# A two-block graph network on one core: TensorE's order of transposes and input products within a pair of graphs

## The chip, the cores and the metric

The kernel runs on one core of one Trainium2 chip. The metric is the device time of one execution in microseconds, and the number compared is the median of several executions. Before the change that median is 465.73 us of 3 runs (465.19 to 466.4).

## The reference

Sixteen graphs of 512 nodes with 128 features go through two blocks. Cut to what matters:

```python
# block 0, per graph: X (512 x 128), adj (512 x 512)
adj_hat = adj + eye; d = sum(adj_hat, -1) ** -0.5
H = (d[:, None] * adj_hat * d[None, :]) @ X
x = layernorm(X + relu(H @ W.T + b))
# block 1
h      = relu(bn1(conv1d(x.T, conv1_w)))                # 1 tap
x_conv = relu(bn2(conv1d(h, conv2_w, pad=8)) + x.T).T   # 17 taps
s      = x @ w_se.T + b_se                              # 3 columns
A      = exp(-|s_n - s_m|^2)                            # 512 x 512
x_nmp  = A @ relu(x @ w_msg.T + b_msg)
gi = concat(x_conv, x_nmp) @ w_ih.T + b_ih;  gh = x @ w_hh.T + b_hh
r, z = sigmoid(gi_r + gh_r), sigmoid(gi_z + gh_z)
n    = tanh(gi_n + r * gh_n)
out  = layernorm(x + (1 - z) * n + z * x)
```

## The kernel before

The sixteen graphs are handled as eight pairs (graph 0 and graph 1 of a pair, `s` in the code). Each engine has its own program written out by hand, and its order is the order in which its instructions are queued; semaphores are the only link between engines. `pair_loop` runs `body(pair, ...)` for pair 0 (`first`), then a hardware loop over pairs 1 to 6 with two bodies in each turn, then pair 7 (`last`). The work is staged over two pairs: while the body of `pair` runs block 1's heavy products for `pair`, it also runs block 0 and the first steps of block 1 for `pair + 1`, and finishes the outputs of `pair - 1`.

Products whose operands need more precision than one pass gives are split into a high and a low half, three matmuls each (`split3`, L304 to L306). Within one body TensorE runs, in this order:

- `conv2` part 0; `dist_rows` (10 transposes, L358 and L360, into banks 4 to 6); `conv2` part 1; `distance` of graph 0 (L400); `conv2` part 2; `distance` of graph 1; `transpose_y1(pair - 1, 1)` (L443); `conv2` part 3. The 17 taps are folded into 5 parts, parts 1 to 4 of 24 or 27 matmuls of 256 columns.
- After a wait for the second exponential (`exp_ok`), `first_layer_in(pair + 1)` for both graphs: x @ W0, 16 passes of 128 columns (L312) into banks 4 and 5; then `conv2` part 4.
- `gather` of graph 0 (A @ messages, L407), `first_layer_adj` of both graphs of `pair + 1` (adjacency product, L321, 64 passes), `gather` of graph 1.
- The gates. For graph 0: R, Z (9 matmuls of 512 columns each), `transpose_x1(pair + 1, 0)` (4 transposes, L328), `gates_n` (9 matmuls). Then `conv1(pair + 1, 0)` (3 matmuls), `messages(pair + 1, 0)` (L348), `transpose_x1(pair + 1, 1)`. For graph 1: R, `conv1(pair + 1, 1)`, `messages(pair + 1, 1)`, Z, `gates_n`. Last `transpose_y1(pair, 0)`.

What hangs on the x1 transposes: ScalarE's `x1_norm` (L508) writes the normalized x1 (`x1N_ok`), TensorE transposes it, ScalarE's `x1_out` copies the bank to `x1T` and to the high half `x1h` (L531, L532), VectorE's `x1_lo` makes the low half `x1l` (L752), and `conv1` waits for both halves. `conv1` of graph 1 also waits for `h_ok` of graph 0. ScalarE's `conv1_out` (L540) turns conv1's bank into `hP` (`h_ok`), from which VectorE makes `far_signals` (L758, L759) and `b2_lo` (L771); then come `message_out(pair + 1, 0)` (L797, L799) and `x1_lo(pair + 1, 1)`, in this order.

ScalarE around the gates runs `gate_r_out(0)` (L617), `gate_z_out(0)` (L621), `x1_out(0)`, `x1_norm(1)`, `conv1_out(0)`, `new_state(0)` (L625), `b2_hi(0)`, `x1_out(1)`, `gate_r_out(1)`. VectorE runs `gate_r_out(0)` (L888), `x1_lo(0)`, `first_shift(1)` (L724), `state_factor(0)` (L902), `new_state_in(0)` (L893, L896), `far_signals(0)`, and so on. `first_shift(1)` waits for the reciprocal root that POOL makes in `first_rsqrt` (L1075), and `x1_norm(1)` waits for that shift.

In the middle of the body VectorE joins the products of conv2: `combine_mixed(0)` (L870 and L872, after part 3), `scale_in(pair + 1, 0)` (L729, which writes `yd`, the adjacency product's input, after `y_mm` and `dinv_ok`), `combine_mixed(1)` (L870 and L872, after part 4), `scale_in(pair + 1, 1)`. POOL's `first_layer_own` (L1086, L1088) starts from `yd`.

SyncE issues all loads and stores, in order: for the pair after, the degree matrix `adjN` of graph 0 (waits `deg_ok`), features `xT` (waits `y_mm`) and nodes `xN` (waits `x1_mm`) of both graphs, `adjN` of graph 1, and both `adjT` (wait `em_ok`); then the stores of the pair before.

Of the kernel before, what the change touches and what calls it, by code (L numbers as in the profile page):

```python
# [25 lines left out]
PAIRS = G // 2  # L26
# [35 lines left out]
def after(pair, slot):  # L62

    return pair * 2 + (slot + 1)
# [7 lines left out]
def of_pair(pair, step, steps):  # L72

    return pair * steps + (step + 1)


def gnn_kernel(nc, t, out):
    ctx = ExitStack()
    with ctx:
# [90 lines left out]
        GATE_R, GATE_Z, GATE_HN, GATE_IN = range(4)  # L170

        def bank(i):
            return ps[:, i, :]
# [127 lines left out]
        def _(pe):  # L301
# [49 lines left out]
            def dist_rows(pair, first):  # L351

                pe.wait_ge(rows_ok, of_pair(pair, 2, 3))
                pe.wait_ge(mb_ok, of_pair(pair, 3, 4))
                pe.wait_ge(h_ok, after(pair, 1))
                for s in range(2):
                    for b in range(NB):
                        nc.tensor.transpose(bank(4 + s)[:, b * P:(b + 1) * P],  # L358
                                            rowsR[:, s, b, :], ident)
                    mm = nc.tensor.transpose(bank(ROWS_BANK)[:, s * P:(s + 1) * P],  # L360
                                             rowsL[:, s].rearrange("p b k -> p (b k)"), ident)
                mm.then_inc(rows_mm, 1)
# [83 lines left out]
            def body(pair, par, first=False, last=False):  # L446
                conv2(pair, 0, first)
                dist_rows(pair, first)
                conv2(pair, 1, first)
                distance(pair, 0)  # L450
                conv2(pair, 2, first)
                distance(pair, 1)
                if not first:
                    transpose_y1(pair - 1, 1)
                conv2(pair, 3, first)
                pe.wait_ge(exp_ok, after(pair, 1))
                if not last:
                    for s in range(2):
                        first_layer_in(pair + 1, s)
                conv2(pair, 4, first)  # L460
                gather(pair, 0)
                if not last:
                    first_layer_adj(pair + 1, 0)
                    first_layer_adj(pair + 1, 1)
                gather(pair, 1)
                if first:
                    pe.wait_ge(w_hi, GATE_WEIGHTS)
                    pe.wait_ge(w_lo, GATE_WEIGHTS)
                gate(pair, par, 0, GATE_R, first)
                gate(pair, par, 0, GATE_Z, first)  # L470
                if not last:
                    transpose_x1(pair + 1, 0)
                gates_n(pair, par, 0, first)
                if not last:
                    conv1(pair + 1, 1 - par, 0, False)
                    messages(pair + 1, 1 - par, 0)
                    transpose_x1(pair + 1, 1)
                gate(pair, par, 1, GATE_R, first)
                if not last:
                    conv1(pair + 1, 1 - par, 1, False)  # L480
                    messages(pair + 1, 1 - par, 1)
                gate(pair, par, 1, GATE_Z, first)
                gates_n(pair, par, 1, first)
                transpose_y1(pair, 0)

            pe.wait_ge(first_in, 16)
            for s in range(2):
# [9 lines left out]
            messages(0, 0, 0)  # L497
            messages(0, 0, 1)
            pair_loop(pe, body)
            transpose_y1(PAIRS - 1, 1)  # L500


        @block.scalar
        def _(act):
# [122 lines left out]
            def body(pair, par, first=False, last=False):  # L627
                b2_copy(pair, first)
                rows_out(pair, first)
                if not first:  # L630
                    new_state(pair - 1, 1)
                exps(pair, 0, first)
                if not last:
                    degree(pair + 1, 0)
                exps(pair, 1, first)
                message_out(pair, 0)
                message_out(pair, 1)
                if not last:
                    degree(pair + 1, 1)
                if not first:  # L640
                    out_norm(pair - 1, 0, False)
                    out_norm(pair - 1, 1, False)
                conv2_out(pair, 0, first)
                conv2_out(pair, 1, first)
                gather_out(pair, 0)
                if not last:
                    x1_norm(pair + 1, 0)
                gather_out(pair, 1)
                gate_r_out(pair, 0, first)
                gate_z_out(pair, 0)  # L650
                if not last:
                    x1_out(pair + 1, 1 - par, 0, not first)
                    x1_norm(pair + 1, 1)
                    conv1_out(pair + 1, 0, False)
                new_state(pair, 0)
                if not last:
                    b2_hi(pair + 1, 0, False)
                    x1_out(pair + 1, 1 - par, 1, not first)
                gate_r_out(pair, 1, first)
                if not last:  # L660
                    near_hi(pair + 1, 0, False)
                    conv1_out(pair + 1, 1, False)
                    b2_hi(pair + 1, 1, False)
                    far_hi(pair + 1, 0, False)
                    near_hi(pair + 1, 1, False)
                gate_z_out(pair, 1)
                if not last:
                    far_hi(pair + 1, 1, False)
                    mixed_hi(pair + 1, 0, False)
                    mixed_hi(pair + 1, 1, False)  # L670
# [35 lines left out]
        def _(dve):  # L706
# [214 lines left out]
            def body(pair, par, first=False, last=False):  # L921
                if first:
                    weights_lo(CONV2_WEIGHTS, GATE_WEIGHTS)
                else:
                    state_out(pair - 1, 1)
                combine_near(pair, par, first)
                mask(pair, 0)
                combine_far(pair, first)
                if not first:
                    second_norm(pair - 1, 0)  # L930
                    second_norm(pair - 1, 1)
                mask(pair, 1)
                if not first:
                    second_shift(pair - 1, 0)
                    second_shift(pair - 1, 1)
                combine_mixed(pair, 0)
                if not last:
                    scale_in(pair + 1, 0)
                combine_mixed(pair, 1)
                if not last:  # L940
                    scale_in(pair + 1, 1)
                xc_lo(pair, 0)
                xc_lo(pair, 1)
                nm_lo(pair, 0)
                if not last:
                    first_layer_out(pair + 1, 0)
                    first_layer_sum(pair + 1, 0)
                    first_layer_norm(pair + 1, 0)
                    first_layer_out(pair + 1, 1)
                    first_shift(pair + 1, 0)  # L950
                nm_lo(pair, 1)
                if not last:
                    first_layer_sum(pair + 1, 1)
                    first_layer_norm(pair + 1, 1)
                gate_r_out(pair, 0)
                if not last:
                    x1_lo(pair + 1, 1 - par, 0)
                    first_shift(pair + 1, 1)
                state_factor(pair, 0)
                new_state_in(pair, 0)  # L960
                if not last:
                    far_signals(pair + 1, 0)
                    b2_lo(pair + 1, 0)
                    message_out(pair + 1, 0, False)
                    x1_lo(pair + 1, 1 - par, 1)
                state_out(pair, 0)
                if not last:
                    mixed_signals(pair + 1, 0, first)
                    near_lo(pair + 1, 0)
                    far_signals(pair + 1, 1)  # L970
                    b2_lo(pair + 1, 1)
                    message_out(pair + 1, 1, False)
                    dist_rows(pair + 1, False)
                    mixed_signals(pair + 1, 1, first)
                    near_lo(pair + 1, 1)
                gate_r_out(pair, 1)
                state_factor(pair, 1)
                if not last:
                    far_lo(pair + 1, 0)
                    far_lo(pair + 1, 1)  # L980
                new_state_in(pair, 1)
                if not last:
                    mixed_lo(pair + 1, 0)
                    mixed_lo(pair + 1, 1)
# [196 lines left out]
```

## Time and profile before

| | |
|---|---|
| profiled execution, its own time | 465.33 us |
| its span, first to last instruction | 463.5 us |
| median of 3 runs | 465.73 us |
| PE busy | 420.6 us, 91% of the span, 2608 instructions |
| PEld (weight loads, overlap PE) | 353.5 us, 76% |
| DVE busy | 359.2 us, 77% |
| ACT busy | 258.0 us, 56% |
| POOL busy | 153.1 us, 33% |
| chain that ended last, by engine | PE 80%, DVE 7%, issue 4%, ACT 3%, POOL 3%, DMA 1% |
| DMA | 48.50 MB, mean 105 GB/s |

PE, DVE, ACT and POOL are TensorE, VectorE, ScalarE and GpSimd. L328 is line 328 of the kernel. Matmuls are pipelined, so the duration of one in the timeline is longer than the distance from its start to the next one's; where one matmul follows another, the distance of the starts is what it costs. In the timeline the bracket at the end of a row is the idle time of the engine before it and what ended it. PEclk is the granted TensorE clock, 1.00 being 2.4 GHz.

### The profile page before, as it was taken

What the parts mean: (1) busy time and instruction counts of PE and PEld (TensorE: products, weight loads), DVE (VectorE), ACT (ScalarE), POOL (GpSimd) and SP (SyncE); (2) the same over time, 40 slices, a digit from 0 to 9 for tenths busy, and PEclk for the clock granted to TensorE, in tenths of its full rate; (3) what the DMA queues carried; (4) which work ended last, traced back from release to release, by engine and by line L of the source; (5) the groups of instructions that cost most, each with busy time, mean ns of one, the idle gap of its engine ahead of it and who ended that gap; (6) DMA issues with size and microseconds to landing.
All of it is one profiled execution on the core that took longest, in us unless ns stands there. A gap on an engine that the chain in (4) does not pass through costs nothing.

```text
span 463.5 us, 7876 instructions
## 1 busy us (share of the span) xinstructions
PE 420.6 (91%) x2608; PEld 353.5 (76%) x2608; DVE 359.2 (77%) x890; ACT 258.0 (56%) x526; POOL 153.1 (33%) x141
## 2 busy tenths in 40 slices
PE   1656889999999999999999999999999999999991
PEld 1654878779877898779887998679877997779580
DVE  1157957689986998699877999699877989599744
ACT  3226574276736666376736566477727574565523
POOL 1253005131543226131733245222723245231212
PEclk9965689999999999999999999999999999999997
DMA  7942028020652028120742047100832053000101
GB/s 243 326 184 63 1 89 297 1 69 1 264 168 64 6 103 288 49 65 0 290 140 68 0 154 276 45 23 1 316 113 68 0 196 120 0 0 1 45 0 46
DMA packets 37124, 48.50 MB, mean 105 GB/s; under 512 B 1520, under 2 KB 18416, under 8 KB 36976
## 3 DMA queue, kind: packets, MB, share of 16 engines
q1 hardware_dynamic: 37104, 48.25, 30.0%
q8 instruction: 10, 0.16, 0.1%
q14 instruction: 10, 0.08, 0.1%
HBM read 44.05 MB, written 4.19 MB: 104 GB/s over the span
## 4 chain that ended last, share of the span: by engine, by line
PE 80%; DVE 7%; issue 4%; ACT 3%; POOL 3%; DMA 1%; DVEq 0%; POOLq 0%; ACTq 0%; SPq 0%
PE ps L304 17%; PE ps L305 15%; PE ps L306 15%; PE ps L321 11%; PE ps L407 10%; PE ps L348 3%; PE ps L312 3%; PE ps L328 2%; PE ps L400 1%; PE ps L443 1%; PE ps L358 1%; DMA adjN<-in_adjN 1%; POOL rstd L1075 1%; DVE w2l L1017 1%; ACT xN L508 1%
## 5 line engine op out<-in xcount | busy, mean ns | idle before, releaser
L304 PE MATMUL ps<-sig_h,w2h 128*128 128x256 f32 x320 | 95.6, 299 | 1.2 <-DVE w2l L1017 1.2
L305 PE MATMUL ps<-sig_l,w2h 128*128 128x256 f32 x320 | 92.2, 288 | 0.0
L306 PE MATMUL ps<-sig_h,w2l 128*128 128x256 f32 x320 | 92.2, 288 | 0.0
L1075 POOL TENSOR_TENSOR rstd<-rstd,neg_half 128x4 f32<-128x4 f32 x32 | 47.4, 1480 | 101.3 <-DVE rstd L719 101.3
L321 PEld LDWEIGHTS ps<-yd,adjT 128*128 128x128 f32 x512 | 62.5, 203 | 9.6 <-issue 9.6
L321 PE MATMUL ps<-yd,adjT 128*128 128x128 f32 x512 | 62.8, 286 | 5.9 <-DVE yd L729 5.9
L304 PEld LDWEIGHTS ps<-sig_h,w2h 128*128 128x128 f32 x320 | 62.3, 195 | 3.7 <-issue 3.7
L508 ACT ACTIVATE xN<-xN,shift,rstd 128x128 f32<-128x128 f32 x64 | 26.4, 483 | 67.8 <-DVE shift L724 67.8
L305 PEld LDWEIGHTS ps<-sig_l,w2h 128*128 128x128 f32 x320 | 62.1, 194 | 0.0
L306 PEld LDWEIGHTS ps<-sig_h,w2l 128*128 128x128 f32 x320 | 62.0, 194 | 0.0
L407 PE MATMUL ps<-em,msg 128*128 128x512 f32 x128 | 57.4, 592 | 0.0
L516 ACT ACTIVATE adjN<-adjN 128x513 f32<-128x513 f32 x64 | 39.5, 621 | 29.0 <-DMA adjN<-in_adjN 29.0
L1075 POOL TENSOR_TENSOR dinv<-deg,neg_half 128x4 f32<-128x4 f32 x16 | 16.2, 1010 | 102.5 <-ACT adjN L516 102.5
L1112 POOL TENSOR_TENSOR gate_tiles<-gate_tiles,x1T 128x512 f32<-128x512 f32 x16 | 23.8, 1486 | 63.5 <-DVE gate_tiles L902 63.5
L407 PEld LDWEIGHTS ps<-em,msg 128*128 128x128 f32 x128 | 23.2, 190 | 23.5 <-issue 23.5
L837 DVE TENSOR_TENSOR em<-em,adjT 128x2048 f32<-128x2048 f32 x16 | 36.6, 2290 | 4.8 <-ACT em L598 4.5
L598 ACT ACTIVATE em<-ps 128x2048 f32<-128x2048 f32 x16 | 30.0, 1875 | 16.1 <-PE ps L400 16.1
L878 DVE SCALAR_TENSOR_TENSOR xcl<-gc,xch 128x512 fp32r<-128x512 f32 x16 | 26.9, 1718 | 5.3 <-ACT xch L605 5.3
L736 DVE SCALAR_TENSOR_TENSOR far<-ps,dinv,far 128x128 f32<-128x128 f32 x64 | 17.9, 341 | 13.1 <-POOL far L1088 13.0
L508 ACT ACTIVATE mixed<-ps,shift,rstd 128x128 f32<-128x128 f32 x64 | 23.2, 457 | 7.4 <-DVE shift L724 7.4
L1088 POOL TENSOR_TENSOR far<-far,b_rep 128x512 f32<-128x512 f32 x16 | 25.4, 1588 | 1.3
L312 PE MATMUL ps<-first_weights,xT 128*128 128x128 f32 x128 | 16.7, 285 | 8.1 <-DMA xT<-in_xT 8.1
(129 smaller groups left out, 928.4 us busy)
## 6 DMA issues: line engine op xcount, KB each, us to landing
adjN<-in_adjN SPq DMA_DIRECT2D x16, 1024.0 KB, 5.5
adjT<-in_adjT SPq DMA_DIRECT2D x16, 1024.0 KB, 7.4
xT<-in_xT SPq DMA_DIRECT2D x16, 256.0 KB, 5.6
xN<-in_xN SPq DMA_DIRECT2D x16, 256.0 KB, 2.7
out<-mixed SPq DMA_DIRECT2D x16, 256.0 KB, 2.4
em<-in_w2T SPq DMA_DIRECT2D x1, 1088.0 KB, 12.0
gate_tiles<-in_staged SPq DMA_DIRECT2D x1, 640.0 KB, 10.4
first_weights<-in_first_weights SPq DMA_DIRECT2D x1, 128.0 KB, 2.1
```

Source lines behind the costliest of these rows:

```text
L304: nc.tensor.matmul(o, wh, parts[0], start=start, stop=False)
L305: nc.tensor.matmul(o, wh, parts[1], start=False, stop=False)
L306: return nc.tensor.matmul(o, wl, parts[0], start=False, stop=stop)
L312: mm = nc.tensor.matmul(bank(Y_BANK[s])[:, b * D:(b + 1) * D], xT[s][:, b * P:(b + 1) * P], w0T, start=True, stop=True)
L321: mm = nc.tensor.matmul(bank(ADJ_BANK[s])[:, nb * D:(nb + 1) * D], adjT[s][:, mb, nb * P:(nb + 1) * P], yd[s][:, mb, :], start=mb == 0, st ...
L407: mm = nc.tensor.matmul(bank(GATHER_BANK[s]), msg[:, s, b, 0:D], em[s][:, b, :], start=b == 0, stop=b == NB - 1)
L508: i = nc.scalar.activation(out_[:, b, :], src[:, b, :], ACT.Identity, bias=sh[:, b:b + 1], scale=rs[:, b:b + 1])
L516: i = nc.scalar.activation(adjN[:, b, :], adjN[:, b, :], ACT.Copy, accum_out=deg[s][:, b:b + 1])
L598: nc.scalar.activation(em[s].rearrange("p a b -> p (a b)"), ps[:, 4:8, :].rearrange("p a b -> p (a b)"), ACT.Exp, scale=2.0).then_inc(exp_ ...
L837: nc.vector.tensor_tensor(em[s], em[s], adjT[s][:], ALU.mult).then_inc(em_ok, 1)
L878: nc.vector.scalar_tensor_tensor(natural(xcl[s][:]), gc[:, :, s, :].rearrange("p r i -> p i r"), 0.0, natural(xch[s][:].bitcast(FP32)), AL ...
L1075: nc.gpsimd.tensor_tensor(out_, src, neg_half[:, 0:out_.shape[1]], ALU.pow).then_inc(done, 1)
```

## The change

TensorE: the x1 transposes of graph 0 (of the next pair) stand between gates R and Z of graph 0, no longer behind Z. The input products `first_layer_in` of the next pair stand behind `conv2` part 4, directly ahead of the gather, no longer ahead of part 4; the wait for `exp_ok` goes with them. The state transposes of graph 0 of a pair stand behind `dist_rows` of the next body, no longer at the end of their own body; the last pair's stand behind the loop. ScalarE: `x1_out` of graph 0 stands ahead of `gate_z_out`. VectorE: both halves of `combine_mixed` stand ahead of both `scale_in`. No instruction is added or taken out.

```diff
--- before.py
+++ after.py
@@ -446,6 +446,8 @@
             def body(pair, par, first=False, last=False):
                 conv2(pair, 0, first)
                 dist_rows(pair, first)
+                if not first:
+                    transpose_y1(pair - 1, 0)
                 conv2(pair, 1, first)
                 distance(pair, 0)
                 conv2(pair, 2, first)
@@ -453,11 +455,11 @@
                 if not first:
                     transpose_y1(pair - 1, 1)
                 conv2(pair, 3, first)
+                conv2(pair, 4, first)
                 pe.wait_ge(exp_ok, after(pair, 1))
                 if not last:
                     for s in range(2):
                         first_layer_in(pair + 1, s)
-                conv2(pair, 4, first)
                 gather(pair, 0)
                 if not last:
                     first_layer_adj(pair + 1, 0)
@@ -467,9 +469,9 @@
                     pe.wait_ge(w_hi, GATE_WEIGHTS)
                     pe.wait_ge(w_lo, GATE_WEIGHTS)
                 gate(pair, par, 0, GATE_R, first)
+                if not last:
+                    transpose_x1(pair + 1, 0)
                 gate(pair, par, 0, GATE_Z, first)
-                if not last:
-                    transpose_x1(pair + 1, 0)
                 gates_n(pair, par, 0, first)
                 if not last:
                     conv1(pair + 1, 1 - par, 0, False)
@@ -481,7 +483,6 @@
                     messages(pair + 1, 1 - par, 1)
                 gate(pair, par, 1, GATE_Z, first)
                 gates_n(pair, par, 1, first)
-                transpose_y1(pair, 0)
 
             pe.wait_ge(first_in, 16)
             for s in range(2):
@@ -497,6 +498,7 @@
             messages(0, 0, 0)
             messages(0, 0, 1)
             pair_loop(pe, body)
+            transpose_y1(PAIRS - 1, 0)
             transpose_y1(PAIRS - 1, 1)
 
 
@@ -647,9 +649,10 @@
                     x1_norm(pair + 1, 0)
                 gather_out(pair, 1)
                 gate_r_out(pair, 0, first)
+                if not last:
+                    x1_out(pair + 1, 1 - par, 0, not first)
                 gate_z_out(pair, 0)
                 if not last:
-                    x1_out(pair + 1, 1 - par, 0, not first)
                     x1_norm(pair + 1, 1)
                     conv1_out(pair + 1, 0, False)
                 new_state(pair, 0)
@@ -934,10 +937,9 @@
                     second_shift(pair - 1, 0)
                     second_shift(pair - 1, 1)
                 combine_mixed(pair, 0)
+                combine_mixed(pair, 1)
                 if not last:
                     scale_in(pair + 1, 0)
-                combine_mixed(pair, 1)
-                if not last:
                     scale_in(pair + 1, 1)
                 xc_lo(pair, 0)
                 xc_lo(pair, 1)
```

## Rows read from the trace of the kernel before

**Rows 1.** Waits of PE, whole run: total us, times, longest us.

```profile
PE ps L304 <- issue: 5.0, 7, 0.7
```

**Rows 2.** Timeline of PE, gates of one pair: start us, us, engine, line.

```profile
246.35 0.60 PE L328 MATMUL ps<-first_weights,xN 128*128 128x128 f32 x4
...
248.66 0.40 PE L306 MATMUL ps<-nmh,wihl 128*128 128x512 f32 x1
249.04 0.47 PE L304 MATMUL ps<-x1h,w1h 128*128 128x512 f32 x1
249.35 0.40 PE L305 MATMUL ps<-x1l,w1h 128*128 128x512 f32 x1
...
250.75 0.66 PE L328 MATMUL ps<-first_weights,xN 128*128 128x128 f32 x4
...
251.47 0.39 PE L305 MATMUL ps<-x1l,whhh 128*128 128x512 f32 x1
...
253.10 0.40 PE L306 MATMUL ps<-nmh,wihl 128*128 128x512 f32 x1
254.22 0.47 PE L304 MATMUL ps<-x1h,w1h 128*128 128x512 f32 x1 [0.72 <-issue]
254.52 0.39 PE L305 MATMUL ps<-x1l,w1h 128*128 128x512 f32 x1
```

**Rows 3.** Timeline of DVE, same stretch.

```profile
246.16 0.42 DVE L888 TENSOR_SCALAR gate_tiles<-gate_tiles 128x512 f32<-128x512 f32 x1
248.25 0.69 DVE L752 TENSOR_TENSOR x1l<-x1T,x1h 128x512 fp32r<-128x512 f32 x1 [1.67 <-ACT x1h L532]
...
250.04 0.69 DVE L896 TENSOR_TENSOR gate_tiles<-ps,gate_tiles 128x512 f32<-128x512 f32 x1
251.40 0.44 DVE L758 TENSOR_TENSOR far<-hP 128x266 f32<-128x266 f32 x1 [0.66 <-ACT hP L540]
...
253.44 0.68 DVE L752 TENSOR_TENSOR x1l<-x1T,x1h 128x512 fp32r<-128x512 f32 x1
```

**Rows 4.** Timeline of ACT, same stretch.

```profile
241.23 1.65 ACT L508 ACTIVATE xN<-xN,shift,rstd 128x128 f32<-128x128 f32 x4 [7.45 <-DVE shift L724]
...
249.05 1.65 ACT L508 ACTIVATE xN<-xN,shift,rstd 128x128 f32<-128x128 f32 x4 [0.83 <-DVE shift L724]
250.60 0.76 ACT L540 ACTIVATE hP<-ps,bn_fac 128x512 f32<-128x512 f32 x1
```

**Rows 5.** Timeline of POOL, same stretch and beside the combination of the conv2 parts.

```profile
246.33 1.11 POOL L1075 TENSOR_TENSOR rstd<-rstd,neg_half 128x4 f32<-128x4 f32 x1 [5.34 <-DVE rstd L719]
...
280.01 1.01 POOL L1075 TENSOR_TENSOR dinv<-deg,neg_half 128x4 f32<-128x4 f32 x1 [1.82 <-ACT adjN L516]
280.98 1.04 POOL L1086 TENSOR_TENSOR far<-yd,dinv 128x512 f32<-128x512 f32 x1
```

**Rows 6.** Timeline of PE from conv2 part 3 to the adjacency product.

```profile
274.83 1.95 PE L312 MATMUL ps<-first_weights,xT 128*128 128x128 f32 x16
...
276.73 0.28 PE L305 MATMUL ps<-sig_l,w2h 128*128 128x256 f32 x1
...
279.51 3.60 PE L407 MATMUL ps<-em,msg 128*128 128x512 f32 x8
282.94 7.31 PE L321 MATMUL ps<-yd,adjT 128*128 128x128 f32 x64
```

**Rows 7.** Timeline of DVE, combination of the conv2 parts.

```profile
278.42 0.75 DVE L870 SCALAR_TENSOR_TENSOR gc<-ps,bn_fac,gc 128x512 f32<-128x512 f32 x1
279.21 0.69 DVE L872 TENSOR_TENSOR gc<-gc,gate_tiles 128x512 f32<-128x512 f32 x1
...
281.19 1.37 DVE L872 TENSOR_TENSOR gc<-gc,gate_tiles 128x512 f32<-128x512 f32 x1
```

**Rows 8.** Stages: us, busy us of each engine, PEclk, DMA share, GB/s.

```profile
61.30:64.70 3.40, 3.40 (x18) 3.40 (x18) 1.96 (x1) 3.40 (x8) 0.00 (x0) 0.51 0.00 0
...
262.29:263.40 1.11, 1.11 (x13) 1.11 (x12) 1.07 (x3) 0.56 (x1) 1.11 (x1) 1.00 0.00 0
```

More of the change, by code:

```diff
@@ L469, in body @@
                 gate(pair, par, 0, GATE_R, first)
-                gate(pair, par, 0, GATE_Z, first)
                 if not last:
                     transpose_x1(pair + 1, 0)
+                gate(pair, par, 0, GATE_Z, first)
                 gates_n(pair, par, 0, first)
```

## The prediction

> **What bounds the kernel now.** The order of reading was: the page's busy times and the chain that ended last, the waits of TensorE, TensorE's timeline over one pair, and only then the engines that release it. The chain is 80% TensorE, so time is won only where TensorE stands still or does less, and the change takes away no instruction. The view of its waits over the whole run has one entry that comes once in each body that prepares a next pair: seven waits of 0.7 us ahead of a matmul of L304, 5.0 us together [rows 1]. "Issue" there only says that the profile found no releaser. The timeline says where it is: ahead of conv1 of graph 1, at 254.22 [rows 2].
>
> To see all that is lost, take distances between starts. Seven 512-column matmuls lie between 251.47 and 253.10, 0.233 us each. The 16 passes of the input products take 276.73 - 274.83 - 0.12 = 1.78 us, 0.111 each; the 23 conv2 starts from 276.73 to the gather at 279.51 are 0.121 apart [rows 6]. By these prices TensorE loses three times between gate Z of graph 0 and gate Z of graph 1 [rows 2]:
> - conv1 of graph 0 could start at 248.66 + 0.23 = 248.89, starts at 249.04, and its second matmul follows 0.31 later instead of 0.23: 0.23 us.
> - x1 transposes of graph 1: from 250.75 to 251.47 are 0.72 us, less 4 x 0.111 and 0.23: 0.05 us.
> - conv1 of graph 1 could start at 253.33; its second matmul starts at 254.52, 1.19 later instead of 0.23: 0.96 us.
>
> Together 1.24 us a body, seven bodies, 8.7 us. More than that this change can't win.
>
> What ends the last one: conv1 of graph 1 needs `x1l` of graph 1, which ends at 253.44 + 0.68 = 254.12. VectorE works without a gap from 251.40 to there; at 251.40 it had idled for 0.66 us for `hP` of graph 0 [rows 3]. `hP` comes from ScalarE's conv1_out at 250.60, which stands behind x1_norm of graph 1 (249.05, 1.65 us), which had waited 0.83 us for VectorE's shift [rows 4]. That shift is queued behind `x1l` of graph 0, at 248.25 after 1.67 us of idle for `x1h` [rows 3], and `x1h` comes from the transposes at 246.35, behind gate Z [rows 2]. So one chain, transposes of graph 0, x1h, x1l, shift, x1_norm of graph 1, conv1_out, far signals, x1l of graph 1, sets the stall.
>
> **Part 1: x1 transposes of graph 0 ahead of gate Z, x1_out ahead of gate_z_out.** The transposes move up by nine matmuls, 9 x 0.233 = 2.1 us, to 244.26. Their input is written at 241.23 + 1.65 = 242.88 [rows 4], so 1.4 us of cover remain. `x1h` was there 1.9 us after the start of the transposes (246.35 to 248.25), with gate_z_out in between, so it is now there by 246.2. VectorE is then in L888 until 246.58 [rows 3] and makes `x1l` of graph 0 until 247.3. POOL's reciprocal root runs from 246.33 to 247.44 [rows 5]; if VectorE's subtraction has to stand behind it, `x1l` ends at 248.1. The shift follows between 247.5 and 248.2. ScalarE does gate_z_out 0.44 later than before (the four transposes now precede Z's matmuls), until 247.6, then x1_norm of graph 1 at 247.65 to 248.25, and is free for conv1_out 1.55 us later (as from 249.05 to 250.60 [rows 4]), at 249.2 to 249.8. Now conv1 itself is the limit: it starts at 248.89 without a wait, its third matmul starts at 249.35 and ends 0.40 later, so conv1_out starts at 249.78 in place of 250.60, 0.82 earlier. Both bounds for POOL give the same.
>
> From there the chain is as before: far signals 0.80 after conv1_out, `x1l` of graph 1 done 2.72 after that, at 253.3, conv1 of graph 1 0.10 later at 253.4. `q2` of graph 0, which VectorE computes ahead of the far signals at 250.04 [rows 3], depends on gates_n alone, which end near 249.05, and is done by 249.9, before `hP`. `x1h` of graph 1 moves with the chain and stays ahead of its `x1l`. TensorE has lost 0.28 less by then and would be ready at 253.05, so a stall of 0.37 plus the slow first step of 0.07 stays. Gain: 1.24 - 0.44 = **0.8 us a body**. What hangs on conv1 of graph 1 (state_out, messages, rows, the signals' halves) moves with it. The delay of gate_z_out costs nothing: tz is needed by VectorE's L902, which had stood behind the shift. SyncE's loads of nodes, released by these transposes, only start earlier.
>
> The Trainium skill, SBUF — State Buffer, section "Who interferes with whom", says that a VectorE instruction with two SBUF inputs and a GpSimd instruction that reads SBUF exclude each other for a whole instruction. By that rule the later bound above, 248.1, would hold, and the sum would be the same.
>
> **Part 2: input products behind conv2 part 4, both combinations ahead of both scale_in.** TensorE's work is the same, in another order. Part 4 starts 1.7 us earlier, at 274.83; the signals it needs are those of part 3, and what it waits for beside them, the combination of part 2, is VectorE's work ahead of the second mask, long done. The wait for `exp_ok` now comes later. I count no gain: from the first input product to the second conv2 matmul is exactly 16 prices of 0.111 and one of 0.121, so changing between the kinds costs nothing, 0 to 0.05 us each way by the transposes above. What it puts at risk is `yd`. The input products end at 279.51 instead of 276.6, y_mm of graph 0 comes near 278.7, and scale_in stands behind two combinations. VectorE starts them at 278.42 [rows 7]; L872 follows 0.79 us later and takes 0.69 to 0.70 us less 0.1 of overlap, so the two combinations of 1.4 us each end at 281.2, `yd` of graph 0 at 281.9, graph 1 at 282.5. The second L872 took 1.37 us beside POOL's L1086 from 280.98 [rows 5, 7]; now L1086 comes after `yd`, but the `dinv` root (280.01 to 281.02) may hold the L872 up by 0.4. So `yd` is there at 281.9 to 282.3, and the adjacency product asks for it at 282.94 [rows 6]: 0.6 to 1.0 us of cover. POOL's own-term work starts 1.0 later than 280.98, and VectorE asks for it only behind both `xcl` operations and `nml`. On SyncE's queue the feature load waits for y_mm behind the load that waits for the degree sums, which end at 280.0, just ahead of `dinv` [rows 5]; y_mm at 278.7 is earlier. Cost 0, and each us that `yd` is late beyond its cover costs one us a body.
>
> **Part 3: state transposes of graph 0 behind dist_rows of the next body.** Four transposes, 0.44 us, leave the path to conv2 part 0 and return in front of part 1: zero in sum. The rows come 0.44 earlier, and their operands are written while gates Z and N of graph 1 run; if they weren't, part 0's products would cover it, and at most the 0.44 could come back as a wait. The second norm of graph 0 reads the result only behind the first mask. Cost 0.
>
> **Sum.** 7 x 0.8 = 5.6 us. Profiled execution 465.33 - 5.6 = 459.7; the median of the runs lies 0.4 above that execution, so 465.73 - 5.6 = **460.1 us**, 1.2% less. The case's own range, 0.65 to 0.95 us a body, is 459.1 to 461.2. A measurement of this kernel can tell about 0.3% (1.4 us) from no change.
>
> **The rivals.**
> - All three stalls vanish (the chain behind conv1_out is shorter than I read it): 8.7 us, 457.0. Against it: VectorE's row of work from 251.40 to 254.12 has no gap. 6%.
> - `yd` becomes the new wait: two combinations, both stretched by POOL, end 0.9 to 1.3 us later than reckoned, and the adjacency product stands for 0.3 to 0.5 us: 0.3 to 0.5 us a body remain, 462.2 to 463.6. 8%.
> - It doesn't do what it says: the chain is set by something that doesn't move (POOL's root, or x1_norm behind a shift that stays where it was), and conv1 of graph 1 starts when it did. For it: POOL's root ends at 247.44 in any case [rows 5]; against: that leaves 1.5 us before x1_norm's old start. Near 465.3. 8%.
> - Slower: the clock. Ten row transposes now become 14 in a row, 1.56 us. In the body of pair 0 the clock stood at 0.51 for 3.40 us [rows 8]; a dip of that size in each of seven bodies costs 7 x 3.40 x 0.49 = 11.7 us, and with the gain the time is 465.7 - 5.6 + 11.7 = 471.8. It decides as soon as each body spends over 1.6 us at half clock. Against it: the ten transposes run at 1.00 [rows 8], and a dip in the clock as long as that one shows in no body after the first (their conv2 matmuls are 0.121 apart as above). The Trainium skill, TensorE: Matmul & The Clock Gate, section "Part 4: PE-mode transpose", says that transposes don't count as activity for the full clock. By that rule this rival would be likelier; the 1.00 beside the ten transposes gives it no support. 6%.
>
> **How the numbers follow.** Forecast 72%, rivals 6, 8, 8 and 6%. The range from 457.0 to 463.5 takes in the forecast, the first rival and nearly all of the second, and leaves out 14 to 16%. Faster by over 0.3% (below 464.3): 72 + 6 + 8 = 86%. Within: 8%. Slower: 6%.
>
> **What would show it.** Right: no idle ahead of conv1 of graph 0, x1_norm of graph 1 some 1 us earlier in the pair, an issue wait of about 0.4 us in place of 0.7 at conv1 of graph 1, a pair's period 0.8 us shorter, `yd` of graph 0 done 0.6 to 1.0 us ahead of the adjacency product. Wrong: a wait of L321 for L729, PEclk under 1.00 behind the rows, or an unchanged period.

## The result and the profile after

The changed kernel takes 460.97 us (median of 4 runs, 459.43 to 462.01), the kernel before 465.88 us (median of 4, 465.19 to 466.4): ratio 0.989, interval 0.987 to 0.991. Measured again beside other kernels (5 runs), it took 460.56 against 466.73 (17 runs): 0.988, interval 0.986 to 0.989. The forecast was 460.1, a gain of 5.6 us; the two comparisons give 4.9 and 6.2. The profiled execution took 461.43 us with a span of 459.6.

The page's busy times of the changed kernel, and the entries of TensorE's waits that changed:

```profile
PE 417.5 (91%) x2608; PEld 353.5 (77%) x2608; DVE 354.8 (77%) x890; ACT 258.3 (56%) x526; POOL 156.1 (34%) x141
```

```profile
PE ps L304 <- issue: 1.8, 7, 0.3
...
PE ps L400 <- ACT nmh L582: 3.7, 1, 3.7
```

The work is the same 2608 matmuls. The seven waits "issue" at L304 fell from 5.0 to 1.8 us, from 0.7 to 0.3 each [rows 1]. The wait of the first distance product for ScalarE (L400, once, in the opening) is 3.7 us here; what the runs show of the opening is told below.

TensorE's timeline in the same pair, to be laid beside [rows 2] (start, us, engine, line):

```profile
243.55 0.60 PE L328 MATMUL ps<-first_weights,xN 128*128 128x128 f32 x4
...
247.94 0.39 PE L306 MATMUL ps<-nmh,wihl 128*128 128x512 f32 x1
248.17 0.39 PE L304 MATMUL ps<-x1h,w1h 128*128 128x512 f32 x1
248.40 0.40 PE L305 MATMUL ps<-x1l,w1h 128*128 128x512 f32 x1
...
249.76 0.60 PE L328 MATMUL ps<-first_weights,xN 128*128 128x128 f32 x4
...
250.43 0.39 PE L305 MATMUL ps<-x1l,whhh 128*128 128x512 f32 x1
...
252.05 0.40 PE L306 MATMUL ps<-nmh,wihl 128*128 128x512 f32 x1
252.70 0.47 PE L304 MATMUL ps<-x1h,w1h 128*128 128x512 f32 x1 [0.26 <-issue]
253.01 0.40 PE L305 MATMUL ps<-x1l,w1h 128*128 128x512 f32 x1
```

The transposes at 243.55 stand ahead of gate Z now. conv1 of graph 0 follows 0.23 us behind the matmul ahead of it (248.17, before that 247.94): nothing is lost. The transposes of graph 1 and the first gate matmul take 250.43 - 249.76 = 0.67 us, which is 4 x 0.111 + 0.23: nothing lost either. conv1 of graph 1 could start at 252.05 + 0.23 = 252.28, starts at 252.70, and its second matmul comes 0.31 later instead of 0.23: 0.50 us remain where 0.96 had been.

The chain behind it, on ScalarE, VectorE and POOL (to be laid beside [rows 3 to 5]):

```profile
240.30 1.65 ACT L510 ACTIVATE xN<-xN,shift,rstd 128x128 f32<-128x128 f32 x4 [7.09 <-DVE shift L727]
...
244.81 0.60 ACT L534 ACTIVATE x1h<-ps 128x512 fp32r<-128x512 f32 x1
246.28 0.69 ACT L623 ACTIVATE gate_tiles<-ps,gbias 128x512 f32<-128x512 f32 x1 [0.87 <-PE ps L306]
246.87 1.65 ACT L510 ACTIVATE xN<-xN,shift,rstd 128x128 f32<-128x128 f32 x4
249.07 0.78 ACT L542 ACTIVATE hP<-ps,bn_fac 128x512 f32<-128x512 f32 x1 [0.56 <-PE ps L306]
```

```profile
245.57 0.69 DVE L755 TENSOR_TENSOR x1l<-x1T,x1h 128x512 fp32r<-128x512 f32 x1
246.55 0.16 DVE L727 SCALAR_TENSOR_TENSOR shift<-mv,rstd 128x4 f32<-128x4 f32 x1 [0.30 <-POOL rstd L1077]
...
249.88 0.44 DVE L761 TENSOR_TENSOR far<-hP 128x266 f32<-128x266 f32 x1 [0.75 <-ACT hP L542]
...
251.92 0.68 DVE L755 TENSOR_TENSOR x1l<-x1T,x1h 128x512 fp32r<-128x512 f32 x1
```

```profile
245.40 1.11 POOL L1077 TENSOR_TENSOR rstd<-rstd,neg_half 128x4 f32<-128x4 f32 x1 [5.33 <-DVE rstd L722]
```

`x1h` starts 1.26 us after the transposes at 243.55 and `x1l` 2.02 after them (1.90 before, behind gate_z_out); x1_norm of graph 1 starts at 246.87 straight behind gate_z_out. conv1_out at 249.07 has idle time before it (0.56 us) that ends with TensorE's matmul: what holds it is conv1 itself, where before it stood behind x1_norm. VectorE's `x1l` (245.57) didn't wait for POOL's root, and the shift behind it did (0.30 us until `rstd`). From there VectorE's row of work to `x1l` of graph 1 (251.92 + 0.68) is as long as it was, 2.72 us.

The middle of the body, VectorE first, then TensorE (beside [rows 6, 7]):

```profile
276.91 0.75 DVE L873 SCALAR_TENSOR_TENSOR gc<-ps,bn_fac,gc 128x512 f32<-128x512 f32 x1
...
279.09 0.69 DVE L875 TENSOR_TENSOR gc<-gc,gate_tiles 128x512 f32<-128x512 f32 x1
279.69 1.28 DVE L732 TENSOR_TENSOR yd<-ps,dinv 128x512 f32<-128x512 f32 x2
```

```profile
278.42 1.01 POOL L1077 TENSOR_TENSOR dinv<-deg,neg_half 128x4 f32<-128x4 f32 x1 [1.75 <-ACT adjN L518]
280.46 1.04 POOL L1088 TENSOR_TENSOR far<-yd,dinv 128x512 f32<-128x512 f32 x1 [1.03 <-DVE yd L732]
```

```profile
276.22 1.95 PE L312 MATMUL ps<-first_weights,xT 128*128 128x128 f32 x16
278.00 3.60 PE L407 MATMUL ps<-em,msg 128*128 128x512 f32 x8
281.44 7.31 PE L321 MATMUL ps<-yd,adjT 128*128 128x128 f32 x64
```

`yd` of both graphs starts at 279.69, so that of graph 0 is done near 280.37; the product asks for it at 281.44. L875 (L872 of before) of the second combination takes 0.69 us where it took 1.37 [rows 7], since POOL's L1088 (L1086 of before), at 280.46, comes behind it now.

A pair's period is the distance of the starts of conv1 of graph 1 from one body to the next. Before, the first and last of seven are at 100.15 and 408.35: six periods of 51.37 us:

```profile
100.15 0.47 PE L304 MATMUL ps<-x1h,w1h 128*128 128x512 f32 x1 [0.72 <-issue]
...
408.35 0.47 PE L304 MATMUL ps<-x1h,w1h 128*128 128x512 f32 x1 [0.72 <-issue]
```

After:

```profile
101.01 0.47 PE L304 MATMUL ps<-x1h,w1h 128*128 128x512 f32 x1 [0.26 <-issue]
...
404.40 0.47 PE L304 MATMUL ps<-x1h,w1h 128*128 128x512 f32 x1 [0.26 <-issue]
```

(404.40 - 101.01) / 6 = 50.57 us, 0.80 less. But the first of them is 0.86 us later than before, though the gates of the first body have already won their 0.8: this execution's opening was 1.7 us longer. The span shows it: 463.5 - 459.6 = 3.9 us and not 5.6.

### The profile page after: what moved, and what is told of

Its sections match the earlier page's. It is cut to its first block, busy times and chain, and to the rows that moved or that the text cites. A ratio compares the mean times of both kernels' runs of the same rounds, so it can differ in the third digit from the quotient of the medians.

```text
span 459.6 us, 7872 instructions
## 1 busy us (share of the span) xinstructions
PE 417.5 (91%) x2608; PEld 353.5 (77%) x2608; DVE 354.8 (77%) x890; ACT 258.3 (56%) x526; POOL 156.1 (34%) x141
## 4 chain that ended last, share of the span: by engine, by line
PE 82%; DVE 6%; issue 3%; ACT 3%; POOL 2%; DMA 1%; DVEq 0%; POOLq 0%; ACTq 0%; SPq 0%
PE ps L304 16%; PE ps L305 16%; PE ps L306 16%; PE ps L321 12%; PE ps L407 10%; PE ps L348 3%; PE ps L312 3%; PE ps L328 2%; PE ps L400 2%; PE ps L443 1%; PE ps L358 1%; DMA adjN<-in_adjN 1%; DVE w2l L1019 1%; POOL rstd L1077 1%; ACT xN L510 1%
## 5 line engine op out<-in xcount | busy, mean ns | idle before, releaser
L304 PE MATMUL ps<-sig_h,w2h 128*128 128x256 f32 x320 | 94.6, 296 | 1.5 <-DVE w2l L1019 1.5
L306 PE MATMUL ps<-sig_h,w2l 128*128 128x256 f32 x320 | 92.3, 288 | 0.0
L304 PEld LDWEIGHTS ps<-sig_h,w2h 128*128 128x128 f32 x320 | 62.4, 195 | 4.4 <-issue 4.1
L306 PEld LDWEIGHTS ps<-sig_h,w2l 128*128 128x128 f32 x320 | 62.2, 194 | 0.0
L840 DVE TENSOR_TENSOR em<-em,adjT 128x2048 f32<-128x2048 f32 x16 | 36.7, 2291 | 6.2 <-ACT em L600 6.2
L881 DVE SCALAR_TENSOR_TENSOR xcl<-gc,xch 128x512 fp32r<-128x512 f32 x16 | 24.7, 1580 | 8.1 <-ACT xch L607 8.1
L1088 POOL TENSOR_TENSOR far<-yd,dinv 128x512 f32<-128x512 f32 x16 | 21.6, 1351 | 6.8 <-DVE yd L732 6.8
```

The costliest lines, as they stand in the source:

```text
L304: nc.tensor.matmul(o, wh, parts[0], start=start, stop=False)
L306: return nc.tensor.matmul(o, wl, parts[0], start=False, stop=stop)
L840: nc.vector.tensor_tensor(em[s], em[s], adjT[s][:], ALU.mult).then_inc(em_ok, 1)
L881: nc.vector.scalar_tensor_tensor(natural(xcl[s][:]), gc[:, :, s, :].rearrange("p r i -> p i r"), 0.0, natural(xch[s][:].bitcast(FP32)), AL ...
```

## The experiments

The theory: the gain comes from the chain that starts with `x1h` of graph 0, so from the move among the gates, with ScalarE's order as a part of it; the other two parts cost and bring nothing. The rivals: grouping TensorE's fp32 passes saves time by itself; the transposes among the rows bring the clock down; the cover of `yd` is thinner than reckoned.

| kernel | period, us | median, us | kernel before beside it, us | ratio and interval |
|---|---|---|---|---|
| changed kernel | 50.57 | 460.97 | 465.88 | 0.989 (0.987 to 0.991) |
| changed kernel again | 50.58 | 460.56 | 466.73 | 0.988 (0.986 to 0.989) |
| e1, gates only | 50.58 | 460.84 | 465.69 | 0.990 (0.988 to 0.992) |
| e2, all but the gates | 51.37 | 465.89 | 465.69 | 1.001 (0.999 to 1.002) |
| e3, transposes only on TensorE | 51.83 | 468.95 | 465.69 | 1.006 (1.004 to 1.008) |
| e4, yd late | 54.72 | 484.06 | 465.82 | 1.038 (1.035 to 1.042) |
| e8, yd a little late | 51.38 | 464.85 | 466.73 | 0.997 (0.996 to 0.999) |
| e7, transposes ahead of R | 51.06 | 463.07 | 465.82 | 0.994 (0.992 to 0.996) |
| e5, x1_lo of graph 1 first | 50.33 | 458.45 | 465.82 | 0.985 (0.982 to 0.987) |
| e6, no stall | 50.09 | 457.93 | 465.82 | 0.983 (0.980 to 0.985) |
| e9, e6 without parts 2 and 3 | 50.16 | 457.48 | 466.73 | 0.981 (0.979 to 0.982) |

**Part 1 alone (e1).** The kernel before, with

```diff
                 gate(pair, par, 0, GATE_R, first)
-                gate(pair, par, 0, GATE_Z, first)
                 if not last:
                     transpose_x1(pair + 1, 0)
+                gate(pair, par, 0, GATE_Z, first)
...
                 gate_r_out(pair, 0, first)
-                gate_z_out(pair, 0)
                 if not last:
                     x1_out(pair + 1, 1 - par, 0, not first)
+                gate_z_out(pair, 0)
+                if not last:
                     x1_norm(pair + 1, 1)
```

> Only the x1 transposes of graph 0 ahead of gate Z and x1_out ahead of gate_z_out; the rest as before. Theory (the chain through x1h, x1l, shift, x1_norm and conv1_out set the stalls): the whole gain is here. A pair's period is 50.56 us as in the changed kernel (before 51.36), and the time is some 5 us below the kernel before, near 460.5. Rival (keeping the fp32 passes together saves time on TensorE): part of the 0.8 us a body is missing, the period lies between 50.6 and 51.3.

Measured: 460.84 us, period 50.58. The whole gain is there without the other two parts.

**Parts 2 and 3 alone (e2).** The changed kernel with the edit above taken back.

> Everything of the change but the move among the gates: input products behind conv2 part 4, both combinations ahead of both scale_in, state transposes of graph 0 behind the rows. Theory: period 51.36 us and the time of the kernel before, 465.9, within 0.3%; the clock stays at 1.00 behind the 14 transposes. Rival (grouping saves): period below 51.3 and time below 465. Rival (clock): PEclk under 1.00 behind the rows and over 470 us.

Measured: 465.89 us, ratio 1.001, period 51.37, the same as before to 0.01 us. Grouping saves nothing. The clock behind the 14 transposes, in this kernel's stages (us, busy us of PE, PEld, DVE, ACT, POOL, then PEclk, DMA share, GB/s):

```profile
261.00:262.60 1.60, 1.60 (x17) 1.60 (x16) 1.60 (x6) 0.99 (x2) 0.67 (x1) 1.00 0.00 0
262.60:266.00 3.40, 3.40 (x32) 3.40 (x31) 3.27 (x6) 2.06 (x5) 1.08 (x1) 1.00 0.00 0
```

PEclk is 1.00 beside them and behind them, and 1.00 as well in stretches round the rows of the six other bodies behind the opening (from 107 to 421 us). The rival of the clock has fallen.

**TensorE's order without ScalarE's (e3).** The kernel before, with only the first half of e1's edit.

> The kernel before with only TensorE's x1 transposes of graph 0 ahead of gate Z; ScalarE keeps gate_z_out ahead of x1_out. Theory (the chain begins at x1h): gate Z ends 0.44 us later, x1_out stands behind its exit, so x1h, x1l, the shift, x1_norm and conv1_out all come 0.44 us later than before: period 51.8 us, 7 x 0.44 = 3 us slower than before, near 469. Rival (early transposes on TensorE are what counts): the period falls toward 50.6 and the time toward 460.

Measured: 468.95 us, period 51.83, that is 0.46 longer than before. ScalarE's rows:

```profile
249.99 0.69 ACT L621 ACTIVATE gate_tiles<-ps,gbias 128x512 f32<-128x512 f32 x1 [1.85 <-PE ps L306]
...
251.05 0.60 ACT L532 ACTIVATE x1h<-ps 128x512 fp32r<-128x512 f32 x1
252.48 1.65 ACT L508 ACTIVATE xN<-xN,shift,rstd 128x128 f32<-128x128 f32 x4 [0.83 <-DVE shift L724]
```

```profile
252.47 0.47 PE L304 MATMUL ps<-x1h,w1h 128*128 128x512 f32 x1 [0.43 <-issue]
```

The transposes are done well before 249.99, but ScalarE waits for gate Z (its idle time ends with PE's L306), and x1_out comes behind gate_z_out. All of the chain moved 0.44 us back, by the four transposes that now precede gate Z's end: from the start of gate R to conv1_out it is 9.28 us (244.76 to 254.04), before 8.84 (241.76 to 250.60). TensorE pays it ahead of conv1 of graph 0, which had no idle before it and now has 0.43 us (the row at 252.47). The early transposes alone are a loss of 0.6%; it is the exchange on ScalarE that turns them into a gain.

**yd late (e4).** The changed kernel, with

```diff
-                if not last:
-                    scale_in(pair + 1, 0)
-                    scale_in(pair + 1, 1)
                 xc_lo(pair, 0)
+                if not last:
+                    scale_in(pair + 1, 0)
+                    scale_in(pair + 1, 1)
                 xc_lo(pair, 1)
```

> The changed kernel with both scale_in behind xc_lo of graph 0 on VectorE, so that yd is late on purpose. Theory (yd has about 1 us of cover and costs one for one beyond it): in the six bodies of the middle xc_lo of graph 0 ends near 283.7 on the changed kernel's scale, yd of graph 0 near 284.4, where the adjacency product asks at 281.44: a wait of L321 for yd of 3.0 us and a period 3.0 us longer, 53.6; in all 6 x 3.0 = 18 us above the changed kernel, near 479. Rival (other slack on TensorE's side takes it up): the period grows by less than 2 us.

Measured: 484.06 us, period 54.72, 4.15 above the changed kernel and not 3.0. The wait is there, and shorter than reckoned; but it isn't all:

```profile
288.41 3.60 PE L407 MATMUL ps<-em,msg 128*128 128x512 f32 x8
294.41 9.04 PE L321 MATMUL ps<-yd,adjT 128*128 128x128 f32 x64 [2.40 <-DVE yd L732]
```

```profile
294.40:296.00 1.60, 1.59 (x12) 1.59 (x13) 1.60 (x2) 0.00 (x0) 1.49 (x2) 0.90 0.73 241
296.00:299.40 3.40, 3.40 (x20) 3.40 (x19) 0.90 (x2) 0.00 (x0) 3.32 (x3) 0.55 0.69 261
299.40:303.20 3.80, 3.80 (x37) 3.80 (x36) 3.04 (x13) 0.00 (x0) 0.16 (x1) 1.00 0.00 0
```

2.40 us of idle, and then the 64 passes take 9.04 us where the changed kernel's row shows 7.31: 1.73 us more. The stages say why: PEclk was still 0.90 over the product's first 1.6 us, then 0.55, mostly the 1.2 GHz level, for 3.4 us, then 1.00 again. In distances of starts, gather to product is 294.41 - 288.41 = 6.00 us here and 281.44 - 278.00 = 3.44 in the changed kernel: 2.56 us. 2.56 + 1.73 = 4.29 us, and the period that holds this stall (conv1 of graph 1 from 263.11 to 317.95) is 54.84 us, 4.27 above the changed kernel's mean. So my "one us for one us" is wrong for this stall: the clock adds to it. All six products of the middle bodies take 9.04 us, behind 2.11 to 2.40 us of idle. That the stall is what brought the clock down is read from its coming ahead of the fall each time, and from the next kernel; what in it the chip reacts to isn't shown.

**yd a little late (e8).** Three additions of VectorE ahead of scale_in in the changed kernel, read by nothing:

```diff
                 if not last:
+                    for i in range(3):
+                        b0 = b0_rep[:, 0:120].unsqueeze(1).to_broadcast([P, NB, 120])
+                        nc.vector.tensor_tensor(pad[:, i], b0, b0, ALU.add)
                     scale_in(pair + 1, 0)
                     scale_in(pair + 1, 1)
```

> The changed kernel with three extra VectorE additions of 120 x 4 columns, some 1.7 us, between the second combination and scale_in; nothing reads what they write. The kernel with yd late by 3.4 us had 2.40 us of idle and then the adjacency product at half clock for 3.4 us, 4.15 us a body together. Theory (each us beyond the cover costs one, and the clock falls only behind the longer stall): yd is there near 282.1 on the changed kernel's scale, idle 0.7 us ahead of the adjacency product, PEclk 1.00 in it, period 51.3 us, 6 x 0.7 = 4.4 us above the changed kernel, near 465. Rival (any stall there brings the clock down): idle 0.7 and the product 1.7 us longer, period 53.0, near 475.

Measured: 464.85 us, period 51.38, 0.80 above the changed kernel. The product's row, and the stages over it:

```profile
282.82 7.41 PE L322 MATMUL ps<-yd,adjT 128*128 128x128 f32 x64 [0.61 <-DVE yd L733]
```

```profile
282.00:285.60 3.60, 2.99 (x25) 2.78 (x25) 3.60 (x5) 2.10 (x3) 2.68 (x2) 1.00 0.66 191
285.60:289.50 3.90, 3.90 (x37) 3.90 (x36) 3.73 (x9) 0.00 (x0) 3.02 (x3) 1.00 0.71 245
```

0.61 us of idle, 64 passes in 7.41 us, PEclk 1.00. Behind this stall the clock stayed. Gather to product is 282.82 - 278.61 = 4.21 us, 0.77 more than the changed kernel's 3.44, so this stall cost somewhat more than its idle time says. VectorE's extra work was 1.7 us (its `yd` starts at 282.08) and the period grew by 0.80: the cover was 0.9 us, within the 0.6 to 1.0 of the prediction.

**The transposes still earlier (e7).** The changed kernel with the x1 transposes of graph 0 ahead of gate R.

> The changed kernel with the x1 transposes of graph 0 ahead of gate R. Theory (x1N of graph 0 is written 1.6 us before the transposes behind R ask for it, and ahead of R they ask 2.1 us earlier): TensorE waits 0.5 us for ScalarE's x1_norm, nothing is won behind it; period 51.1 us, 6 to 7 x 0.5 = 3.5 us above the changed kernel, near 464.5. Rival (the earlier the better): period at or below 50.56.

Measured: 463.07 us, period 51.06, 0.49 longer. The transposes wait for x1_norm:

```profile
241.26 0.66 PE L328 MATMUL ps<-first_weights,xN 128*128 128x128 f32 x4 [0.38 <-ACT xN L510]
```

Of the three places tried (ahead of R, between R and Z, behind Z) the one between R and Z is the best: there the input is ready, ahead of R it isn't. The total is 2.1 to 2.5 us above the changed kernel's two medians, less than the 3.5 expected; six periods of 0.49 make 2.9.

**What the last stall hangs on (e5).** The changed kernel, with VectorE's

```diff
                     b2_lo(pair + 1, 0)
-                    message_out(pair + 1, 0, False)
                     x1_lo(pair + 1, 1 - par, 1)
+                    message_out(pair + 1, 0, False)
```

> The changed kernel with x1_lo of graph 1 ahead of message_out of graph 0 on VectorE. Theory (VectorE's row of work from hP to x1l of graph 1 is what leaves the last 0.35 us stall at conv1 of graph 1): x1l is done 0.26 us earlier, held by x1h at 251.63; the period is 50.3 us, 7 x 0.26 = 1.8 us below the changed kernel, near 459.1. Rival (the stall comes from h_ok or something else): period unchanged at 50.56.

Measured: 458.45 us, period 50.33. VectorE and ScalarE:

```profile
249.90 0.69 DVE L755 TENSOR_TENSOR x1l<-x1T,x1h 128x512 fp32r<-128x512 f32 x1 [0.34 <-ACT x1h L534]
250.51 0.56 DVE L800 TENSOR_TENSOR msg<-ps,bias_rep 128x393 f32<-128x393 f32 x1
```

```profile
249.28 0.59 ACT L534 ACTIVATE x1h<-ps 128x512 fp32r<-128x512 f32 x1
```

`x1l` now starts when `x1h` is written (0.34 us of idle before it, ended by ACT's x1h) and no longer behind the messages. The period is 0.24 us shorter, where 0.26 had been expected.

**No stall (e6).** The changed kernel, with three edits:

```diff
                     conv1(pair + 1, 1 - par, 0, False)
+                    transpose_x1(pair + 1, 1)
                     messages(pair + 1, 1 - par, 0)
-                    transpose_x1(pair + 1, 1)
...
+                if not last:
+                    x1_out(pair + 1, 1 - par, 1, not first)
                 new_state(pair, 0)
                 if not last:
                     b2_hi(pair + 1, 0, False)
-                    x1_out(pair + 1, 1 - par, 1, not first)
...
                     far_signals(pair + 1, 0)
+                    x1_lo(pair + 1, 1 - par, 1)
                     b2_lo(pair + 1, 0)
                     message_out(pair + 1, 0, False)
-                    x1_lo(pair + 1, 1 - par, 1)
```

> The changed kernel with x1 transposes of graph 1 ahead of messages of graph 0, x1_out of graph 1 ahead of new_state, x1_lo of graph 1 directly behind the far signals. Theory: both halves of x1 of graph 1 are there before TensorE asks, no idle is left at conv1 of graph 1, the period is 50.12 us (51.36 less all of 1.24), 0.44 below the changed kernel; 7 x 0.44 = 3.1 us, near 457.8. Rival (a new wait, for messages or b2 halves that are now later): period 50.3 or more.

Measured: 457.93 us, period 50.09. TensorE's rows:

```profile
249.41 0.39 PE L304 MATMUL ps<-x1h,w1h 128*128 128x512 f32 x1
249.65 0.39 PE L305 MATMUL ps<-x1l,w1h 128*128 128x512 f32 x1
```

```profile
247.99 0.86 DVE L756 TENSOR_TENSOR x1l<-x1T,x1h 128x512 fp32r<-128x512 f32 x1
```

conv1 of graph 1 has no idle before it, its second matmul follows 0.24 later, and `x1l`, started at 247.99, was done 0.6 us ahead. The period is 1.28 below that of the kernel before; the prediction had counted 1.24 as all there is to win. The three edits were made together; one like the third is e5, the other two weren't tried alone. This version beats both kernels: 1.7% below the kernel before (interval 1.5 to 2.0), where the changed kernel is 1.1 to 1.2% below.

**The same without parts 2 and 3 (e9).**

> The kernel before with part 1 and the three edits of the kernel without a stall (x1 transposes of graph 1 ahead of messages of graph 0, x1_out of graph 1 ahead of new_state, x1_lo of graph 1 behind the far signals), but with parts 2 and 3 of the change left out. Theory (parts 2 and 3 bring nothing): period 50.09 us and the time of the kernel without a stall, 457.9 within 0.3%. Rival (once the stalls are gone, parts 2 and 3 matter): period 50.2 or more.

Measured: 457.48 us, ratio 0.981 (0.979 to 0.982), against 0.983 (0.980 to 0.985) of e6. In the median, parts 2 and 3 aren't needed here either. The mean period of 50.16 lies between the 50.09 of the theory and the 50.2 of the rival: five of its six periods are 50.07 to 50.12, and one is 50.46. In that body x1_norm of graph 1 ends only when TensorE already asks for it:

```profile
194.86 1.65 ACT L508 ACTIVATE xN<-xN,shift,rstd 128x128 f32<-128x128 f32 x4 [0.48 <-DVE shift L726]
```

```profile
196.56 0.66 PE L328 MATMUL ps<-first_weights,xN 128*128 128x128 f32 x4
```

It ends at 194.86 + 1.65 = 196.51; in the body before, TensorE's transposes began 5.33 us after those of graph 0 (at 190.96 here), which would be 196.29. In the other bodies of this version the norm ends 0.12 to 0.36 us ahead of the transposes; in e6, which has parts 2 and 3, it ends 0.36 or 0.37 us ahead in every body. So there parts 2 and 3 may be worth some cover; this rests on one profiled execution of each and isn't shown further.

**The changed kernel once more.**

> The changed kernel itself once more, beside the two below on one chip. Its profiled execution had reached the first pair's conv1 at 101.0 us, the kernels e1, e5, e6 at 99.0 to 99.7. Expected: the same period, 50.56 us, with an opening that varies by 1 to 2 us from one execution to the next (the clock level and the first big wait), and a median of 460.2 to 461.2. If the opening were slower because of the change, it would come out above 101 again.

Measured: 460.56 us, period 50.58; the first pair's conv1 of graph 1 at 99.46 us, not 101.01. So the late opening of the first profile wasn't the change's. Its wait at L400:

```profile
PE ps L400 <- ACT nmh L582: 5.2, 1, 5.2
```

In the opening this one wait is 2.5 us in the kernel before, 3.7 in the first profile after, 5.2 here, 5.1 in e1 and e2, where nothing that precedes it was changed. It isn't what made the first profile late, since it is shorter there. The clock of the stretch ahead of it doesn't set it alone either: PEclk from 36 to 57 us was 0.56 before, 0.68 in the first profile after and 0.73 in the second, but in e6 and e9, both at 0.72, the wait is 3.9 and 5.1 us.

Of the 1.55 us between the two openings of the changed kernel, 1.13 are there already at conv1 of graph 0 of the very first pair (36.71 and 35.58). They come with the second adjacency product of the opening; the first row is of the first profile after, the second of this one:

```profile
22.86 6.70 PE L321 MATMUL ps<-yd,adjT 128*128 128x128 f32 x32 [4.77 <-DVE yd L732]
```

```profile
22.84 5.44 PE L321 MATMUL ps<-yd,adjT 128*128 128x128 f32 x32 [4.21 <-DVE yd L732]
```

The same 32 passes took 1.26 us longer, and PEclk from 24 to 30 us was 0.59 in the first profile and 0.78 in this one. The kernel before and e1 have 5.44 us, e3 6.42. What sets that clock from one execution to the next wasn't tested.

## Why the prediction was right, and where it was off

**The chain and the sum of part 1** held by their steps. conv1_out came to be held by conv1 (idle ended by PE), as forecast, and not by POOL or the shift. x1_norm of graph 1 starts 5.82 us behind the start of gate R (241.05 to 246.87), before 7.29 (241.76 to 249.05): 1.47 us earlier, where the working had 0.8 to 1.4. The gain was 0.80 us a body, forecast 0.8; e1 has it alone. The remaining stall was put at 0.44 us and is 0.50 in the row; e6, which removes it, won 0.48. By the prediction's own three losses the gain would then be 1.24 - 0.50 = 0.74 us. Another 0.04 lies in a stretch that it hadn't counted, from conv1's second matmul of graph 0 to the transposes of graph 1: 1.40 us before (249.35 to 250.75), 1.36 after (248.40 to 249.76). That the two small errors cancel is luck.

**The costs of zero** of parts 2 and 3: e2 gives 51.37 against 51.37 us. Nothing came back as a wait. The prediction's first ground for part 2 was circular, though: the price of 0.111 us had been taken from the very stretch (274.83 to 276.73) that it was then said to match. The transposes, 0 to 0.05 us, were its only separate ground, and e2 is what shows it.

**The cover of yd** was put at 0.6 to 1.0 us; the rows show 1.07 (281.44 - 280.37), just above it, and e8 0.9. The upper bound of a held-up L872 (0.4 us) didn't come true: it took 0.69 us from 279.09, while POOL's `dinv` root ran from 278.42 to 279.43.

**The price of that rival was wrong.** "Each us that yd is late beyond its cover costs one us a body" holds roughly for 0.61 us of idle (period 0.80 longer) but not for 2.40 (4.15). The term left out is the clock behind the stall, 1.73 us in the product's own duration. Within the rival's own 0.3 to 0.5 us it would have changed nothing, but e4 is 18 us slower than the kernel before.

**The time.** The forecast of 460.1 lies 0.9 and 0.5 us below the two medians. The gain by the first comparison is 4.9 us against 7 x 0.80 = 5.6, by the second 6.2. Six periods at 0.79 to 0.80 less stand in both traces of the changed kernel and in e1, and the first body has its 0.81 too (from gate R to conv1 of graph 1 12.46 us before, 87.69 to 100.15, and 11.65 after, 89.36 to 101.01). What the rows show beside that is the opening, which moved by 1.7 and 1.55 us between profiled executions and which I had taken as fixed. So that the total came within 1 us of the forecast is the sum's merit only as far as the 5.6 us go. The sum also rested on one profiled execution of the kernel before and its own opening.

**The rivals.** "All three stalls vanish" was wrong for this change, as VectorE's gapless row said, but e6, a further change, shows that about the bound of 1.24 us could be won (1.28). "It doesn't do what it says" didn't come true: x1_norm and the shift moved with the chain. e3 shows what it hung on: with ScalarE's half left out, the same move of the transposes is a loss. The clock rival was excluded by e2's 1.00.

## What to carry to other kernels

Where TensorE is nearly always busy, take the distances of starts and add up what exceeds the plain price: the waits list gave 5.0 us, the distances 8.7, and the latter was what a reordering could win. Follow a short stall back through the engines' queues to its first operation and move that one on every engine it passes; moved on one alone, its result still waits in the next queue. An order that delays another operand is free only while its cover lasts, and where a stall is followed by a lower clock, it costs more than the wait itself.

## What the runs showed of the hardware

- **The clock fell behind one stall and not behind another at the same place.** 0.61 us of idle ahead of the adjacency product: PEclk 1.00. 2.40 us at the same place: 0.90 over the product's first 1.6 us and 0.55 over the next 3.4, in a kernel whose mean period is longer by 4.15 us, and all six periods of that kernel lie between 54.56 and 54.87.
- **VectorE was not held up by POOL's small operations.** `x1l` of graph 0, a subtraction of two operands in SBUF, ran from 245.57 in 0.69 us while POOL's root on 128 x 4 elements was under way from 245.40 to 246.51 by the profile, whose spans on POOL are rough. The Trainium skill, SBUF — State Buffer, section "Who interferes with whom", has the two exclude each other for a whole instruction; here the measurement decides for these 128 x 4 operations, with VectorE the one that is not held up. The other way round the trace agrees better: a root of POOL that began at 273.69, just behind the start of VectorE's mask (L840, two operands in SBUF, 273.52, 2.29 us), took 2.98 us instead of 1.0 to 1.1. Beside POOL's 128 x 512 products the same kind of VectorE operation did take 1.37 instead of 0.69 us [rows 5, 7].
- **Transposes on TensorE kept the full clock:** 14 in a row, PEclk 1.00 in the 1.6 us beside them and the 3.4 us behind. The Trainium skill, TensorE: Matmul & The Clock Gate, section "Part 4: PE-mode transpose", would have them not count as activity; between matmuls as they stand here, e2 shows no effect of that.
